# Four segments of 1024 tokens and rings of four buffers in a mixture-of-experts loop

### What does this kernel compute?

```python
g = jnp.einsum('th,ehi->tei', x, Wg)          # H = 128, I = 64, E = 64
u = jnp.einsum('th,ehi->tei', x, Wu)
h = jax.nn.silu(g) * u * coef[:, :, None]     # coef is 0 for an expert that a token did not choose
moe_out = jnp.einsum('tei,eih->th', h, Wd)
shared = jax.nn.silu(x @ SWg) * (x @ SWu) @ SWd
return (moe_out + shared).reshape(orig_shape)
```

### What was edited?

The 4096 tokens are taken in four segments of 1024 (two blocks) instead of two halves of 2048 (four blocks), so a unit is the same nine matmuls and their number stays 144, but a pair has two units for each load of its weights. The weights of the shared expert and of the first two pairs stay in SBUF for all segments; pairs 3 to 17 are loaded and split anew in each. The coefficient is multiplied onto `silu(gate)` by POOL (`sgc`), DVE multiplies that onto the up projection in place in PSUM, and `hh` and `hl` are formed from PSUM. The low part of the weights is formed by POOL and not by DVE. Gate has two PSUM banks, up and h have four, the output two. The down projection stands three units behind. `raw`, the split weights, `cb`, `hh` and `hl` have four buffers each. Where a removed passage is long, only its first line is shown; the whole of it stands in the listing above.

```diff
-    HALF = T // 2
-    HB = HALF // BLK
+    SEG = 2 * BLK
+    NS = T // SEG
     UN = 4
+    FEWEST = 12
...
-        mt = [sb(f"mt{b}", [P, BLK]) for b in range(2)]
...
+        sgc = [sb(f"sgc{b}", [P, BLK]) for b in range(2)]
+        hh = [hh_all[:, q * BLK:(q + 1) * BLK] for q in range(4)]
+        hl = [hl_all[:, q * BLK:(q + 1) * BLK] for q in range(4)]
...
+        def g_bank(b):
+            return gu_ps[:, b, :]
+        def y_bank(b):
+            return gu_ps[:, 2 + b, :]
+        def u_bank(q):
+            return y_ps[:, q, :]
+        def columns(s, b):
+            return slice(s * SEG + b * BLK, s * SEG + (b + 1) * BLK)
+        def pairs(eng):
+            return (eng.value_load(more[0:1, 0:1], min_val=0, max_val=NE - FEWEST) + 1) // 2 + FEWEST // 2
...
-            def load_weights(h, chosen):
-                s = H[h]
+            def load_weights(chosen, to, done):
+                gate_up = to[:, 0:2 * D].rearrange("p (what m i) -> p m what i", what=2, m=PAIR)
                 for m, e in enumerate(chosen):
                     pick = bass.ds(e, 1)
-                    sp.dma_start(gate_up[:, m], wgu[pick].rearrange("a h w i -> (a h) w i")).then_inc(s["raw_in"], 16)
...
+                    sp.dma_start(gate_up[:, m], wgu[pick].rearrange("a h w i -> (a h) w i")).then_inc(done, 16)
+                    sp.dma_start(to[m * DI:(m + 1) * DI, 2 * D:3 * D],
+                                 wd[pick].rearrange("a i h -> (a i) h")).then_inc(done, 16)
+            def load_coefs(s, chosen, to, done):
                 for m, e in enumerate(chosen):
-                    sp.dma_start(cb[b][m * DI:(m + 1) * DI, :],
...
+                    sp.dma_start(to[m * DI:(m + 1) * DI, :],
+                                 coef_dram[bass.ds(e, 1), s * SEG:(s + 1) * SEG].to_broadcast([DI, SEG])
+                                 ).then_inc(done, 16)
...
+            for s in range(NS):
+                c = S[s]
+                if s == 0:
+                    chosen = experts(1)
+                    load_weights(chosen, raw[2], c["raw_in2"])
+                    for q in range(NCH):
+                        sp.wait_ge(coeft_out[q], 32)
+                    load_coefs(0, chosen, cb_1[:, :], first_cb_in[0])
+                    chosen = experts(2)
+                    load_weights(chosen, raw[3], c["raw_in3"])
+                    load_coefs(0, chosen, cb_2[:, :], first_cb_in[1])
+                for k in range(3, 3 + UN):
+                    chosen = experts(k)
+                    q = k - 3
+                    if s > 0 and k == 3:
+                        sp.wait_ge(S[s - 1]["w_l_ready"], lows(s - 1, n_pairs))
+                    if s == 0 and k >= 5:
+                        sp.wait_ge(c["w_l_ready"], k - 4)
+                    load_weights(chosen, raw[q], c[f"raw_in{q}"])
+                    if s > 0 and k == 3:
+                        sp.wait_ge(S[s - 1]["sgc_ready"], 2 * n_pairs)
+                    load_coefs(s, chosen, cb[q][:, :], c[f"cb_in{q}"])
+                if s > 0:
+                    store_results(s - 1)
+                if s + 1 < NS:
+                    load_first_coefs(s + 1)
+                def load_later(k, i, u):
+                    chosen = experts(k)
+                    sp.wait_ge(c["w_l_ready"], lows(s, k - UN))
+                    load_weights(chosen, raw[u], c[f"raw_in{u}"])
+                    sp.wait_ge(c["sgc_ready"], 2 * (k - UN))
+                    load_coefs(s, chosen, cb[u][:, :], c[f"cb_in{u}"])
+                later_pairs(sp, 3 + UN, n_pairs, load_later)
...
+            def down(s, n, b, w, q, first=False):
+                pe.wait_ge(S[s]["hl_ready"], n + 1)
+                if first and s > 0:
+                    pe.wait_ge(res_ready, 2 * s + b - 1)
                 wh, wl = (v[:, 2 * D:3 * D] for v in w)
-                mm3(y_ps[:, b, :], (wh, wl), (hh[b % 2][:, :], hl[b % 2][:, :]),
...
+                mm3(y_bank(b), (wh, wl), (hh[q], hl[q]), start=first).then_inc(S[s]["down_done"], 1)
+            def gate_up(s, n, b, w, q):
                 if not isinstance(n, int) or n >= 2:
-                    pe.wait_ge(s["m_ready"], n - 1)
-                at = blocks_of(h, b)
-                for what, name in ((0, "g_ready"), (1, "u_ready")):
+                    pe.wait_ge(S[s]["silu_ready"], n - 1)
+                if not isinstance(n, int) or n >= 4:
+                    pe.wait_ge(S[s]["hl_ready"], n - 3)
+                at = columns(s, b)
+                for what, to in ((0, g_bank(b)), (1, u_bank(q))):
                     wh, wl = (v[:, what * D:(what + 1) * D] for v in w)
-                    mm3(gu_ps[:, 2 * (b % 2) + what, :], (wh, wl), (xh[:, at], xl[:, at])).then_inc(s[name], 1)
...
+                def one(k, w, before, oldest, odd):
+                    at = 2 * odd
+                    pe.wait_ge(c["w_l_ready"], lows(s, k))
+                    gate_up(s, 2 * k, 0, w, at)
+                    down(s, 2 * k - 3, 1, oldest, at + 1)
+                    gate_up(s, 2 * k + 1, 1, w, at + 1)
+                    down(s, 2 * k - 2, 0, before, (at + 2) % 4)
...
+            def silu(s, n, b):
+                c = S[s]
                 if isinstance(n, int) and n < 2:
-                    if h == 1:
-                        act.wait_ge(H[0]["down_done"], last_n + (n + 3))
+                    if s > 0:
+                        act.wait_ge(S[s - 1]["sgc_ready"], 2 * n_pairs + (n - 1))
+                elif isinstance(n, int) and n < 4:
+                    act.wait_ge(c["h_ready"], n - 1)
                 else:
-                    act.wait_ge(s["down_done"], n - 1)
...
+                    act.wait_ge(c["sgc_ready"], n - 3)
+                act.wait_ge(c["gu_ready"], 2 * n + 1)
+                act.activation(sg[b][:, :], g_bank(b), ACT.Silu).then_inc(c["silu_ready"], 1)
+            def high(s, n, q):
+                c = S[s]
+                if isinstance(n, int) and n < 4:
+                    if s > 0:
+                        act.wait_ge(S[s - 1]["down_done"], units(n_pairs) - 1 + n % 2)
+                else:
+                    act.wait_ge(c["down_done"], n - 3)
+                act.wait_ge(c["h_ready"], n + 1)
+                act.activation(hh[q], u_bank(q), ACT.Copy).then_inc(c["hh_ready"], 1)
...
+            def times_up(s, n, b, q):
+                c = S[s]
                 if isinstance(n, int) and n < 2:
-                    if h == 1:
-                        dve.wait_ge(H[0]["h_ready"], last_n + (n + 3))
+                    dve.wait_ge(c["silu_ready"], n + 1)
+                    by = sg[b]
                 else:
-                    dve.wait_ge(s["h_ready"], n - 1)
...
+                    dve.wait_ge(c["sgc_ready"], n - 1)
+                    by = sgc[b]
+                dve.wait_ge(c["gu_ready"], 2 * n + 2)
+                dve.tensor_tensor(u_bank(q), u_bank(q), by[:, :], ALU.mult).then_inc(c["h_ready"], 1)
+            def low(s, n, q):
+                c = S[s]
+                dve.wait_ge(c["hh_ready"], n + 1)
+                dve.tensor_tensor(hl[q], u_bank(q), hh[q].bitcast(F32), ALU.subtract).then_inc(c["hl_ready"], 1)
...
-            def weigh(h, n, b, b_cb):
...
+            def weigh(s, n, b, by):
+                c = S[s]
+                if isinstance(n, int) and n < 4:
+                    if s > 0:
+                        pool.wait_ge(S[s - 1]["h_ready"], units(n_pairs) + (n - 3))
                 else:
-                    pool.wait_ge(s["hl_ready"], n - 1)
...
+                    pool.wait_ge(c["h_ready"], n - 1)
+                pool.wait_ge(c["silu_ready"], n + 1)
+                pool.tensor_tensor(sgc[b][:, :], sg[b][:, :], by[:, b * BLK:(b + 1) * BLK], ALU.mult)\
+                    .then_inc(c["sgc_ready"], 1)
+            def split_low(s, k, to, of, high):
+                pool.wait_ge(S[s]["w_h_ready"], lows(s, k))
+                pool.tensor_tensor(to[:, :], of, high[:, :].bitcast(F32), ALU.subtract).then_inc(S[s]["w_l_ready"], 1)
+            def segment(s):
+                c = S[s]
+                pool.wait_ge(first_cb_in[0], 32 * (s + 1))
+                weigh(s, 2, 0, cb_1)
+                weigh(s, 3, 1, cb_1)
+                def one(k, q, by):
+                    weigh(s, 2 * k - 2, 0, by)
+                    split_low(s, k, ring_l[q], raw[q], ring_h[q])
+                    weigh(s, 2 * k - 1, 1, by)
+                pool.wait_ge(first_cb_in[1], 32 * (s + 1))
+                one(3, 0, cb_2)
+                pool.wait_ge(c["cb_in0"], 32)
+                one(4, 1, cb[0])
```

More of the change, by code:

```diff
@@ L119, in recurrent_block_kernel @@
         wb_bf = sb("wb_bf", [P, P], BF16)
-        bits = sb("bits", [P, 2 * BLK], BF16)
-        syn = sb("syn", [P, 2 * BLK], BF16)
-        sgn = sb("sgn", [P, 2 * BLK], BF16)
+        WP = 3 * D
+        raw_all = sb("raw_all", [P, UN * WP])
+        raw = [raw_all[:, q * WP:(q + 1) * WP] for q in range(UN)]
```

(249 more changed lines are left out.)

281 lines of the change are left out of this document (71 added, 210 removed).

### What did one profiled run look like?

How to read it: one execution, slowest core, us unless ns; L and a number is a source line. 1 busy time by engine, 2 the same in 40 slices (tenths; PEclk the granted TensorE clock), 3 DMA queues, 4 the chain that set the end, 5 groups by cost and what they waited for, 6 DMA issues and landing times.

```text
span 469.8 us, 7019 instructions
## 1 busy us (share of the span) xinstructions
PE 380.1 (81%) x1571; PEld 288.3 (61%) x1572; DVE 349.7 (74%) x700; ACT 238.9 (51%) x426; POOL 258.7 (55%) x194
## 2 busy tenths in 40 slices
PE   0660949488998899898998988899898998988994
PEld 0560936366666666666666666666666666666663
DVE  5993699836777777777677679767777777777776
ACT  1680636245555455555555564555555455554552
POOL 1421375025666666665666664566666666666661
PEclk9965559889999999999999999999999999999998
DMA  7000000129455665455654454866445655556652
GB/s 254 2 0 0 3 1 18 28 57 199 109 113 117 148 137 122 110 116 141 133 137 106 116 125 93 218 143 141 108 114 114 159 130 118 113 116 150 134 123 91
DMA packets 36611, 51.20 MB, mean 109 GB/s; under 512 B 22896, under 2 KB 29680, under 8 KB 31984
## 3 DMA queue, kind: packets, MB, share of 16 engines
q1 hardware_dynamic: 36592, 50.99, 46.5%
HBM read 47.83 MB, written 3.15 MB: 109 GB/s over the span
## 4 chain that ended last, share of the span: by engine, by line
DVE 30%; PE 20%; issue 20%; POOL 17%; ACT 8%; DMA 2%; SPq 1%; POOLq 0%; DVEq 0%; ACTq 0%
POOL ht L1180 17%; DVE hl L988 10%; DVE mt L1001 5%; ACT hh L759 5%; PE y_ps L392 4%; PE gu_ps L392 4%; PE gu_ps L394 4%; PE gu_ps L393 4%; PE y_ps L394 2%; PE y_ps L393 2%; DMA cb<-coef_by_expert 1%; DVE taken L946 1%; DVE bn L833 1%; DMA x_sb<-in_x 1%; DVE wsel L950 1%
## 5 line engine op out<-in xcount | busy, mean ns | idle before, releaser
L1180 POOL TENSOR_TENSOR ht<-mt,cb 128x512 f32<-128x512 f32 x136 | 214.5, 1577 | 122.0 <-DVE mt L1001 120.0
L1001 DVE TENSOR_TENSOR mt<-gu_ps,sg 128x512 f32<-128x512 f32 x144 | 98.6, 684 | 68.8 <-PE gu_ps L394 68.6
L988 DVE TENSOR_TENSOR hl<-ht,hh 128x512 fp32r<-128x512 f32 x144 | 122.8, 853 | 21.6 <-ACT hh L759 21.6
L764 ACT ACTIVATE sg<-gu_ps 128x512 f32<-128x512 f32 x144 | 86.4, 600 | 101.9 <-PE gu_ps L394 97.5
L759 ACT ACTIVATE hh<-ht 128x512 fp32r<-128x512 f32 x144 | 91.0, 632 | 62.9 <-POOL ht L1180 57.6
L392 PE MATMUL gu_ps<-xh,w_l 128*128 128x512 f32 x272 | 110.8, 407 | 9.9 <-DVE w_l L982 9.9
L394 PE MATMUL gu_ps<-xh,w_h 128*128 128x512 f32 x272 | 107.3, 394 | 0.0
L393 PE MATMUL gu_ps<-xl,w_h 128*128 128x512 f32 x272 | 107.0, 393 | 0.0
L392 PE MATMUL y_ps<-hh,w_l 128*128 128x512 f32 x136 | 57.9, 426 | 25.7 <-DVE hl L988 25.7
L392 PEld LDWEIGHTS gu_ps<-xh,w_l 128*128 128x128 f32 x272 | 51.1, 188 | 34.4 <-issue 23.4
L982 DVE TENSOR_TENSOR w_l<-raw,w_h 128x384 fp32r<-128x384 f32 x36 | 58.4, 1622 | 0.5 <-ACT w_h L749 0.5
(11 more groups left out here) (186 smaller groups left out, 351.4 us busy)
## 6 DMA issues: line engine op xcount, KB each, us to landing
cb<-coef_by_expert SPq DMA_DIRECT2D x72, 512.0 KB, 5.6
raw<-in_wgu SPq DMA_DIRECT2D x72, 64.0 KB, 2.2
raw<-in_wd SPq DMA_DIRECT2D x72, 32.0 KB, 2.1
x_sb<-in_x SPq DMA_DIRECT2D x8, 256.0 KB, 5.0
out_y<-xn SPq DMA_DIRECT2D x8, 256.0 KB, 4.4
coef_by_expert<-sfc SPq DMA_DIRECT2D x8, 128.0 KB, 2.5
cst<-in_const SPq DMA_DIRECT2D x1, 360.0 KB, 6.4
wle_sb<-in_wle_pad SPq DMA_DIRECT2D x1, 256.0 KB, 4.6
```

Source lines behind the costliest of these rows:

```text
L764: act.activation(sg[b % 2][:, :], gu_ps[:, 2 * (b % 2), :], ACT.Silu).then_inc(s["silu_ready"], 1)
L988: dve.tensor_tensor(hl[b % 2][:, :], ht[b % 2][:, :], hh[b % 2][:, :].bitcast(F32), ALU.subtract)\
L1001: dve.tensor_tensor(mt[b % 2][:, :], gu_ps[:, 2 * (b % 2) + 1, :], sg[b % 2][:, :], ALU.mult)\
L1180: pool.tensor_tensor(ht[b % 2][:, :], mt[b % 2][:, :], by, ALU.mult).then_inc(s["h_ready"], 1)
```

### How long did it take before?

| what | value |
|---|---|
| time, median of 3 runs | 470.78 us (470.56 to 473.88) |
| span of the profiled execution | 469.8 us |
| PE busy / DVE busy | 380.1 us (81%) / 349.7 us (74%) |
| POOL busy / ACT busy | 258.7 us (55%) / 238.9 us (51%) |
| chain that ended last, by engine | DVE 30%; PE 20%; issue 20%; POOL 17%; ACT 8% |
| TensorE matmuls from 120 to 200 us, granted clock | 294, at 1.00 |
| share of the 16 DMA engines from 200 to 285 us | 57.1% |
| transfer issues of the main loop | `raw` 72 + 72, `cb` 72 |
| first weight transfer issued | at 102.5 us |
| last `ht` begins | at 458.8 us |

### Faster or slower?

Run time went up by 8.0%.

The kernel after takes 510.19 us (median of 4 runs, 508.57 to 510.79) against 470.67 us for the kernel before in the same session: a ratio of 1.0804, 95% interval 1.076 to 1.0848. It is slower by 8%, some 39.5 us. The number of matmuls is the same (1571).

A forecast was written before the change was run, and what follows sets the result against it. SyncE's issue queue was taken as the limit: 60 pairs x 5.65 = 339 us, plus start, coefficients, stores and boundaries, from 102.5 us gives 478 us; with the tail about 490. Predicted 489 us, slower by 4%, range 470 to 504.

The forecast's parts named there:

- SyncE's pace as the new limit: SyncE queue: six issues a pair then serve two units, 5.65 us against TensorE's 4.2 us; slower by over 1% 0.80.
- The time per pair: SyncE queue, each pair load: 4.04 us of issues, 1.4 us to register loads' end, about 0.2 us after release, 5.65 us.
- pairs 1 and 2 of the first segment: Start of the SyncE queue: the first two pairs, loaded whole, add about 10 us.
- 57 ring pairs, without the first of each later segment: SyncE queue: most of the 60 pair loads (four segments, 15 each) put at 5.65 us each, 339 us for 60.
- first ring pair of segments 2, 3, 4, with its waits: SyncE queue after each of three boundaries: a 5.65 us pair load plus an estimated 3 us wait.
- coefficients of pairs 1 and 2 for three segments: SyncE queue: loading the coefficients of these pairs again for three further segments adds 14 us.
- early stores: SyncE queue: the early stores add 4 us.
- The row of before: SyncE timeline, kernel before: from a burst's end at 211.96 to the register loads' end at 213.4, 1.4 us.
- The waits at the segment boundaries: Three boundaries: SyncE waits for the last pair to be split and weighed, 3 us each, 9 us.
- The tail: End of the kernel: the last landing and the chain to the store add 11 to 14 us.
- The gain that was hidden: Loop: the elementwise hold goes, TensorE could save 53 us; if SyncE keeps up with 4.2 us a pair, about 425 us.
- Transfers and POOL as no limit: Loop: the hardware's transfer share (57%) is no limit; POOL's two products and one split stay under 5.65 us a pair.

### Why the direction was right and the size was short

**The main cause.** The kernel got slower because the instruction stream of SyncE, which issues all transfers, became the limit. With four segments in place of two halves, pairs 3 to 17 of the experts are loaded four times and not twice, and each load buys two units of work (18 matmuls, 4.2 us at 2.10 us a unit) in place of four. SyncE needs about 5.8 us for such a load (333.0 us for 57 of them): 4.0 us for six issues, 1.2 us to fetch two expert numbers into registers, the rest in branches and address arithmetic. With those two fetches taken away, every pair then loading experts 0 and 1, and the number of transfers unchanged, the kernel took 436.73 us, where the changed kernel takes 510.19 and the kernel before 470.74. With the fetches doubled it took 584.94 us. The same doubling in the kernel with two halves left it at 470.81 us.

**SyncE's pace as the new limit: right.** The forecast read it from three rows of the kernel before, where the queue still waited about 4 us in each pair and so was 1% of the chain: the length of a burst of issues (4.04 us), the time from its end to the end of the register loads (1.4 us), and the time from the release to the next issue (0.2 us). This was the step that gave the direction, and it held: the fetches taken away, the fetches doubled, and the fetches doubled in the kernel before moved the time as it says (436.73, 584.94 and 470.81 us).

**The time per pair: the mis-sized term, and the step that failed.** The forecast put 60 pairs at 5.65 us each, 339 us, and the end of SyncE's last coefficient issue at 478 us; it came at 493.0 us. These are the parts, by the starts and ends in SyncE's queue:

| part | forecast | measured |
|---|---|---|
| pairs 1 and 2 of the first segment (102.6 to 112.6 us) | 10 us | 10.0 us |
| 57 ring pairs, without the first of each later segment | 57 x 5.65 = 322 us | 333.0 us |
| first ring pair of segments 2, 3, 4, with its waits | 3 x 8.65 = 26 us | 27.3 us |
| coefficients of pairs 1 and 2 for three segments | 14 us | 16.9 us |
| early stores | 4 us | 3.3 us |
| sum | 376 us | 390.5 us |

Of the 57 pairs, the 13 that are written out ahead of the loop took 5.45 us each, but the 44 in the loop took 5.96 us each. The row of before was a step in the middle of the four-fold body, where the gap between bursts in the kernel after is 1.6 to 1.7 us; where the loop turns it is 2.3 us, and 2.6 us where it begins (139.14 to 141.73). In the first segment the steps inside the body took 5.67 to 5.86 us from one burst's start to the next, and the two that turn the loop 6.26 and 6.22 us. One step was taken for the mean of all. Over all 57 pairs this is 11 of the 14.5 us that the sum lacks; another 2.9 us are the coefficients of pairs 1 and 2, and why they took longer was not taken apart.

**The waits at the segment boundaries: a size that was nearly right by luck, with a wrong reason.** The forecast gave 3 us at each for the last pair to be split and weighed. SyncE's waits for POOL's products are 1.8 us over the three boundaries together. Most of the cost lies in the way out of the two nested loops: from the end of the last burst of the first segment at 204.27 to the next fetch of an expert number at 206.4 there are 2.1 us with nothing but branches and loop arithmetic in the trace (2.0 us at the next boundary, 302.36 to 304.4). The timeline of the queue in the kernel after:

```profile
203.15 1.12 SPq L373 DMA_DIRECT2D cb<-coef_by_expert  x2
208.22 0.61 SPq L367 DMA_DIRECT2D raw_all<-in_wgu  x1
...
211.60 2.17 SPq L373 DMA_DIRECT2D cb<-coef_by_expert  x2
```

and the register work on line 360 from 203 to 213 us (durations, first and last start):

```profile
L360 SPq TENSOR_LOAD <-order x2: 267/272/276, 206.4 to 207.0; - x2
```

**The tail: short too.** The forecast added 11 to 14 us to the last issue, and 489 us uses only 11 of them; from the end of that issue at 493.0 to the end of the span at 508.6 it is 15.6 us, since both units of the last pair had still to pass. The 15.0 us of the queue (493.0 less 478) and 4.6 us of the tail lead from 489 us to the profiled 508.6 us; the median of the measured times, 510.19 us, is another 1.6 us longer: the profiled execution itself took 510.43 us, 1.8 us more than its span. The range to 504 us was too narrow for these together.

**The gain that was hidden: real.** The forecast said that the new order would let TensorE set the pace at 2.10 us a unit, about 425 us in all, if the queue kept up. With the fetches gone it nearly does: about 2.2 us a unit (TensorE busy for 197.75 of 200 us) and 436.73 us, so 34 us below the kernel before. The chain of elementwise work that held the old loop at 2.47 us a unit no longer holds it. Of the 12 us above 425, a part lies at the start: from 125 to 140 us TensorE was busy for 13.14 of 15 us at a granted clock of 0.89, from 140 to 400 us the clock was 1.00. At 2.19 in place of 2.10 us a unit, the 91.4 units from 200 to 400 us cost 8 us more than forecast, the transposes of two boundaries included. Why a unit takes 2.19 us was not taken apart. This run computes with the wrong experts, so it shows what the order of work can reach and is no kernel to use.

**Transfers and POOL as no limit: right.** The forecast held the transfer engines (57% then) and POOL's two jobs under the queue's pace. With the coefficient transfers cut to an eighth after the start, 25.92 MB in place of 54.36, the kernel still took 506.60 us. POOL's two products and one split take 2 x 1.29 + 1.00 = 3.6 us a pair.

The Trainium skill, "Perfetto Trace Analysis", section "Optimizing DMA Performance", names a case near this one: a kernel can be bound on the sequencer that issues its DMAs, whose track then is solid with DMA slices that are not the movement of the data. This trace agrees in part, with 44% of the last chain on SPq and a mean DMA share of 0.49 from 307 to 402 us. But the slices of the six issues fill only 3.2 of the 5.8 us of a pair (2 x 0.58 + 2 x 0.47 + 1.12), and what freed the kernel was to take the fetches and their arithmetic out of the rest. The section's remedy is large descriptors. Nothing here speaks for it: two coefficient issues took 1.12 us with rows of 2048 numbers (before), 1.12 to 1.13 us with 1024 (after) and 1.13 us with 128. The page's section "DMA Optimizations" has another remedy, to spread the issues over other engines' queues; it was not tried.

### What carries over to other kernels?

Before a tile is halved, cost the queue that feeds it: add up its issues, its register loads and its branches for one step, and compare this with the compute that one step now buys. A queue that waits hardly shows in the chain that ended last (SPq had 1% of it before, with 137.1 us of waits for the weight buffer), and its own length must be read from a burst plus the gap that it would have without the wait. Take the mean over a whole turn of the loop, with its entry and its exit, and not the step that is easiest to read.

### What did the runs show of the hardware?

The issue of a transfer has a price of its own, apart from its size: 0.47 us each for 32 KB and for 256 KB of coefficients, and 0.58 us for gate and up weights. It does not fall when the address is a constant: with the expert numbers fixed at 0 and 1 the gate and up issues took 0.58 to 0.60 us, and the down issues 0.60 to 0.61 us in place of 0.47.

Fetching one number into a register takes 0.6 us from start to start (212.3 and 212.9 us in the kernel before), of which the load itself is 0.27 us. The Trainium skill, "DMA: Bandwidth & Descriptors", section "Latency and other measured facts", gives a floor of about 600 ns for such a load. The trace agrees if the address arithmetic and the range check beside it are counted, and not for the load alone.

POOL's product got faster, and what DVE does beside it is the likely reason. These are the groups of the page of the kernel before (busy us, mean ns), and then those of the kernel after:

```profile
L1180 POOL TENSOR_TENSOR ht<-mt,cb 128x512 f32<-128x512 f32 x136 | 214.5, 1577 | 122.0 <-DVE mt L1001 120.0
...
L988 DVE TENSOR_TENSOR hl<-ht,hh 128x512 fp32r<-128x512 f32 x144 | 122.8, 853 | 21.6 <-ACT hh L759 21.6
...
L982 DVE TENSOR_TENSOR w_l<-raw,w_h 128x384 fp32r<-128x384 f32 x36 | 58.4, 1622 | 0.5 <-ACT w_h L749 0.5
```

```profile
L1241 POOL TENSOR_TENSOR sgc<-sg,cb 128x512 f32<-128x512 f32 x136 | 175.9, 1294 | 71.8 <-ACT sg L813 60.8
...
L1246 POOL TENSOR_TENSOR ring_l<-raw_all,ring_h 128x384 fp32r<-128x384 f32 x60 | 60.1, 1002 | 80.7 <-ACT ring_h L801 80.0
L1065 DVE TENSOR_TENSOR hl_all<-y_ps,hh_all 128x512 fp32r<-128x512 f32 x144 | 98.1, 681 | 5.2 <-ACT hh_all L823 5.1
```

The same product of two SBUF tiles on POOL fell from 1577 to 1294 ns, and DVE's `hl` from 853 to 681 ns. In the kernel before DVE read both of its inputs of `hl` and `w_l` from SBUF while POOL did the same; in the kernel after each of DVE's two loop instructions has one input in PSUM. In the run without SyncE's register loads POOL and DVE are both busier (152.31 and 123.16 of 200 us, against 119.68 and 100.41 in the kernel after), and the product still took 1297 ns. Two overlaps in the kernel before, from its timeline:

```profile
220.28 1.29 POOL L1180 TENSOR_TENSOR ht<-mt,cb 128x512 f32<-128x512 f32 x1 [0.31 <-DVE mt L1001]
...
220.73 1.39 DVE L988 TENSOR_TENSOR hl<-ht,hh 128x512 fp32r<-128x512 f32 x1 [0.53 <-ACT hh L759]
...
222.65 0.68 DVE L988 TENSOR_TENSOR hl<-ht,hh 128x512 fp32r<-128x512 f32 x1
...
222.81 1.68 POOL L1180 TENSOR_TENSOR ht<-mt,cb 128x512 f32<-128x512 f32 x1 [1.23 <-DVE mt L1001]
```

DVE's subtraction takes 1.39 us when it begins inside POOL's product, and 0.68 us when it begins first; then it is POOL's product that takes 1.68 in place of 1.29 us. The Trainium skill, "SBUF — State Buffer", section "Who interferes with whom", says that a `tensor_tensor` with both inputs in SBUF contends with GpSimd's reads, because its second input comes through a read interface that the two engines share. These rows agree with it. It was not tested in a run of its own, and POOL's first input also changed, from DVE's `mt` to ACT's `sg`.
